# One wait of the gather queue moved: the first group of a round waits for the sums of the second

### Which function is being tuned?

```python
all_msgs = jnp.einsum('nh,thd->ntd', h, message_W) + message_b
msg = all_msgs[src, edge_type]
messages = jax.ops.segment_sum(msg, dst, num_segments=num_nodes)
gi = messages @ gru_w_ih.T + gru_b_ih
gh = h @ gru_w_hh.T + gru_b_hh
i_r, i_z, i_n = jnp.split(gi, 3, axis=-1)
h_r, h_z, h_n = jnp.split(gh, 3, axis=-1)
r = jax.nn.sigmoid(i_r + h_r)
z = jax.nn.sigmoid(i_z + h_z)
n = jnp.tanh(i_n + r * h_n)
gru = (1.0 - z) * n + z * h
...
x = _layernorm(x + gru, axis=-1)
```

### What was edited?

GpSimd waits for the second group's sums of the round before in front of the first group's gathers of a round, and has no wait of its own in front of the second group. The wait in front of the third group stays. As TensorE sums the first group ahead of the second in every round, the new wait covers both.

```diff
             def gather_packed(r):
                 for c, n, start in groups(r):
-                    pool.wait_ge(tiles_done[c], r)
+                    if c != 1:
+                        pool.wait_ge(tiles_done[max(c, 1)], r)
                     for k in range(start, start + n - (c == 2 and fetches(r))):
                         a = column(r, k)
                         gather(rows[:, k, :], src_T[:, a:a + 1], gathered_last[k] if r == LAST else gathered[c])
```

### Where does the old version spend its time?

How to read it: one execution, slowest core, us unless ns; L and a number is a source line. 1 busy time by engine, 2 the same in 40 slices (tenths; PEclk the granted TensorE clock), 3 DMA queues, 4 the chain that set the end, 5 groups by cost and what they waited for, 6 DMA issues and landing times.

```text
span 2469.5 us, 34514 instructions
## 1 busy us (share of the span) xinstructions
PE 1448.6 (59%) x6561; PEld 1078.3 (44%) x6657; DVE 1250.6 (51%) x4650; ACT 587.5 (24%) x1489; POOL 1486.8 (60%) x1578
## 2 busy tenths in 40 slices
PE   0465575656656555655655656665656646566566
PEld 0455453444444444444444444444444434444444
DVE  5477354454545445454545545454545544545455
ACT  1222422222222122222222222222222222222221
POOL 6456565665666666666566665656566665665662
PEclk9777677777877778787778878777777777877777
DMA  4111111121212211211122112111111121111111
GB/s 104 36 45 52 49 53 49 52 53 50 53 52 52 52 51 52 52 52 52 50 52 54 52 51 53 53 49 53 50 52 51 52 53 50 53 51 51 52 52 32
DMA packets 100626, 128.44 MB, mean 52 GB/s; under 512 B 33280, under 2 KB 74959, under 8 KB 100478
## 3 DMA queue, kind: packets, MB, share of 16 engines
q0 software_dynamic: 50112, 102.73, 15.9%
q1 hardware_dynamic: 46584, 23.07, 3.4%
q10 hardware_dynamic: 3782, 0.93, 0.2%
HBM read 120.16 MB, written 6.40 MB: 51 GB/s over the span
## 4 chain that ended last, share of the span: by engine, by line
ACTq 35%; issue 32%; ACT 12%; DVE 10%; PE 5%; another core or an unknown queue 4%; DVEq 2%; DMA 0%; SPq 0%
ACTq L889 30%; ACT sums_room L719 5%; ACTq L885 4%; ACT counts L719 2%; PE msg L1670 2%; DVE onehot L1143 1%; PE agg L1643 1%; ACT gates L835 1%; ACT loop_row L719 1%; DVE work L1310 1%; DVE t_pre L1233 1%; DVE codes L1307 1%; ACT agg L719 1%; DVE sums_room L1192 1%
## 5 line engine op out<-in xcount | busy, mean ns | idle before, releaser
L654 POOL DMA_INDIRECT rows<-in_x_dram,src_T x1531 | 1451.8, 948 | 927.5 <-issue 410.1
L1670 PE MATMUL msg<-sums_room,w_type 128*128 128x320 f32 (+1 forms) x1552 | 570.9, 536 | 310.5 <-ACT agg L719 236.7
L1670 PEld LDWEIGHTS msg<-sums_room,w_type 128*128 128x128 f32 x1552 | 372.3, 248 | 485.4 <-ACT agg L719 255.8
L1643 PE MATMUL agg<-onehot,rows 128*128 128x128 f32 x3090 | 426.9, 294 | 29.5 <-issue 26.9
L1643 PEld LDWEIGHTS agg<-onehot,rows 128*128 128x128 f32 x3090 | 400.9, 207 | 38.5 <-issue 33.1
L719 ACT ACTIVATE sums_room<-agg 128x512 f32<-128x512 f32 x293 | 172.8, 590 | 683.8 <-issue 630.4
L1689 PE MATMUL turn<-loops,spread 1*128 1x128 bf16 x88 | 24.6, 279 | 525.0 <-issue 327.3
L1231 DVE TENSOR_TENSOR t_rh<-rz,gates 128x128 f32<-128x128 f32 x97 | 27.8, 287 | 506.6 <-ACT rz L828 430.8
L1143 DVE TENSOR_TENSOR onehot<-code_T,codes 128x640 f32<-128x640 f32 (+1 forms) x294 | 244.3, 859 | 41.5 <-remote 28.0
L1689 PEld LDWEIGHTS turn<-loops,spread 1*128 1x128 bf16 x88 | 8.7, 99 | 541.9 <-issue 338.4
L719 ACT ACTIVATE x_turned<-cnt 128x128 f32<-128x128 f32 x97 | 26.9, 277 | 853.7 <-issue 769.6
(11 more groups left out here) (216 smaller groups left out, 1247.7 us busy)
## 6 DMA issues: line engine op xcount, KB each, us to landing
rows<-in_x_dram ACTq DMA_DIRECT2D x1792, 0.5 KB
rows<-in_x_dram,src_T POOLq DMA_INDIRECT x1531
x_next<-in_x_dram SPq DMA_DIRECT2D x97, 64.0 KB
out_dram<-out_tile SPq DMA_DIRECT2D x97, 64.0 KB
x_tile<-in_x_dram SPq DMA_DIRECT2D x96, 64.0 KB
work<-in_dst_dram SPq DMA_DIRECT2D x1, 609.4 KB
work<-in_src_dram SPq DMA_DIRECT2D x1, 609.4 KB
work<-in_edge_type_dram SPq DMA_DIRECT2D x1, 609.4 KB
```

Of the source, the lines that this page charges most:

```text
L654: nc.gpsimd.indirect_dma_start(out=to, out_offset=None, in_=x[:, :], in_offset=bass.IndirectOffsetOnAxis(ap=index, axis=0),).then_inc(done ...
L1643: last = nc.tensor.matmul(agg[c][:, ds(offs[c][k] * TYPES, CODES)], place[:, slot, :], onehot[c][:, k, :], start=False, stop=True, skip_gr ...
L1670: nc.tensor.matmul(msg[:, 0:cols], w_type[:, t, :], sums[:, t, 0:cols], start=t == 0, stop=False, skip_group_check=True)
```

### How long did it take before?

| | before |
|---|---|
| median of 3 runs | 2474.81 us (2471.35 to 2486.14) |
| profiled execution | 2471.62 us, span 2469.5 us |
| TensorE busy | 1448.6 us (59%) |
| VectorE busy | 1250.6 us (51%) |
| ScalarE busy, without its DMA issues | 587.5 us (24%) |
| GpSimd busy | 1486.8 us (60%) |
| granted TensorE clock, mean | 0.774 |

### What did the forecast say?

ScalarE's issue of row loads was taken to bound the kernel; gains and losses sum to near zero in about 85 packed rounds, plus a few microseconds at the first and last, giving 2470 us, range 2435 to 2505.

### What happened to the run time?

The edit cost 14.0% of the run time.

The changed kernel takes 2827.47 us (median of 10 runs, 2813.77 to 2841.45), the kernel before 2479.17 us on the same chips: a ratio of 1.140, 95% interval 1.137 to 1.144. It is slower by about 350 us. The profiled execution took 2841.07 us, its span is 2838.9 us.

A forecast was written before the change was run, and what follows sets the result against it.

The forecast's parts named there:

- What bounds the kernel: Where the change acts, ScalarE, not GpSimd: its single-row loads are 30% of the chain, issue time between pieces another 32%.
- The rows land in time: First group's six gathers end at 1625.8, TensorE sums them at 1627.72; 3 to 4 us of slack absorb late rows.
- The 1.5 us: TensorE's waits for gathered rows in the kernel before: twice in 2,000 us, so the gathers arrive early enough.
- The two idle pieces of a round become one of the same sum, ... so ScalarE should gain about what it loses: GpSimd's joined idle time ends inside the stretch of 16 loads; sum near zero in the 85 or so packed rounds.
- The prediction's own pair of stretches: ScalarE's 16 loads: 12.91 us where GpSimd gathered nearly throughout, 6.95 us where it idled 4.53 us.
- its rule: Idle time of GpSimd shortens ScalarE's work of issuing row loads.
- their new start: In the round shown, the first group's gathers would start near 1618.33, where the second group started, instead of 1606.60.
- The way to slower: Merged idle time falls partly where ScalarE issues nothing: 43 us lost, 2515 us; chance of over 1% slower 0.21.

### Why was the prediction wrong?

The prediction was 2470 us, no change; the time was 2827.47 us, 14% slower. In most rounds ScalarE issues 16 loads of one row each ahead of its copies of TensorE's three groups of sums, and 8 more between the second copy and the third.

- **What bounds the kernel: right, as far as it went.** ScalarE's issue of row loads led the chain before (30% of the span) and leads it after (31%). The pace of these loads does depend on GpSimd: in one round of the changed kernel 16 took 5.99 us where GpSimd was idle, and 8 took 11.76 us beside its gathers.
- **The rows land in time: right, from a row that doesn't show it.** TensorE waited 28.1 us in all for gathered rows in the changed kernel, not enough to matter beside 350 us. The 1.5 us that the prediction took for this wait in the kernel before are TensorE's wait for ScalarE's row loads; they are 1.5 us in the changed kernel too.
- **"The two idle pieces of a round become one of the same sum, ... so ScalarE should gain about what it loses": this is the step that failed.** Idle time is not worth the same wherever it lies. Joined, it fell on the third copy and the 16 loads ahead, which then need only some 6 us and cannot use more of it. The 8 loads behind the second copy lost their share: the gathers no longer stop after the sixth. Over the trace they took 333 us more in sum, the 16s gave back 46 us. The slow loads lie late in a run of gathers: those that began in its first 4 us took 0.42 us each, those that began beyond 12 us took 2.97 us. The prediction's own pair of stretches didn't carry its rule: it set 16 loads in 12.91 us, "where GpSimd gathered nearly throughout", against 16 in 6.95 us with 4.53 us of idling. But GpSimd idled 2.67 us and then 1.69 us (1541.46 to 1543.15) within the 12.91 us too, as its timeline in the kernel before shows:

```profile
1534.27 0.94 POOL L654 DMA_INDIRECT rows<-in_x_dram,src_T  x1 [2.67 <-remote]
...
1543.44 0.95 POOL L654 DMA_INDIRECT rows<-in_x_dram,src_T  x1 [1.97 <-remote]
```

- **The loop was missed.** In ScalarE's queue the third copy stands behind those 8 loads. TensorE applies the weights only after this copy, and sums the second group after the weights. With the old wait the first six gathers of the next round needed none of this; with the new one they wait for all of it. The prediction put their new start where the second sums had ended before, as if these would stay in place. So a late load delays the gathers, and the gathers, once they run, hold the next round's loads. GpSimd's idle time was not of the same sum either: it rose from 927.5 to 1300.7 us.
- **The way to slower was named, but its size was not worked out:** half a microsecond a round (43 us) was allowed for idle time in the wrong place; the kernel lost about 350 us, 4.1 us for each of 85 rounds.

The main cause is shown by what takes the loss away. With all 24 loads ahead of the copies the new wait costs 3.6% (2572.79 us, 1.042 of the kernel before on its chip, against 2447.84 us, 1.006 of it on another chip, with the old waits), with no loads at all about 3.6% again (2490.94 us against 2405.68 us), and with the 8 loads in front of the third copy 14%. So some ten points are the 8 loads that crawl in an unbroken run of gathers and hold up the third copy. A stop put into that run after the sixth gather brought the median of the 8 loads from 13.32 to 4.19 us and the kernel from 1.140 to 1.072 of the time before, though it is a wait more. A wait put back in front of the second group for sums already seen made no stop and changed nothing (2820.74 us in one run, 1.144).

The remaining 3.6% comes with the new wait alone. In the kernel without loads the chain of waits shows a closed loop of 24.58 us through six gathers, their landing, the first and second sums and the weights between them, in which 10 matmuls of the second sums take 9.2 us.

### What carries over to other kernels?

When a wait is moved, follow the loop it closes: what must happen before the new event, on every engine's queue, and whether the waiting work in turn slows one of those steps. Idle time of an engine off the chain can be what lets another engine through; before two pauses are joined into one, look at which instructions ran in each, and how long a run of work becomes where the other pause was. Work that only fills a queue, such as loads for later rounds, is best kept out from in front of a copy that others wait for when its pace depends on something else. Here that was worth ten points under the new wait and nothing under the old ones (1.006).

### What did the runs show of the hardware?

Late in a long run of GpSimd's indirect gathers, instructions of ScalarE that only move registers or issue a small DMA come at some 0.7 us each, or twice that, instead of 0.03 to 0.21 us, and recover some 3 us behind the last gather. A load of three of them took 0.42 us in the first 4 us of a run and 2.97 us beyond 12 us, as means over the changed kernel. The 16 DMA engines were not full then: their mean busy share was 0.28 between 1508.00 and 1513.70 us of the changed kernel. Without loads a similar stall showed on TensorE under the new wait: it waited 445.9 us in 276 pieces for its own issue of the sums between 400 and 2350 us, against 103.7 us under the old waits. Why an instruction is held there is not settled by these runs; that it hangs on the run of gathers is what the stop shows: it brought the 8 loads from a median of 13.32 to 4.19 us.

A gather's 0.95 us is not its landing: in the kernel without loads and with the new wait the sixth gather of a round began at 1535.11 us and its rows landed 2.39 us later in the chain, 1.44 us behind the end of its 0.95 us. The Trainium skill, "Perfetto Trace Analysis", section "DMA Instruction — SWDGE (GPSIMD)", says that for such a DMA the profiler's end is the moment when the last descriptor has been generated, not when the data have been moved; the trace agrees, with these 1.44 us.

TensorE's clock is no clear part of the loss. After 8.33 us of idling the weights took 6.23 us at a mean granted clock of 0.73 (1520.00 to 1526.30 us), between the levels of 2.4 GHz (1.0) and 1.2 GHz (0.5); in a round of the kernel before, with the engine busy up to then, they took 4.47 us at 1.00. But the kernel before had such rounds too: after 4.17 us of idling they took 7.04 us there, and the clock was 0.70 from 1611.00 to 1617.00 us. Over the kernel the busy time of these matmuls grew from 570.9 to 599.8 us only.
